# First weight blocks and first context tiles loaded by the sync engine behind the first inputs

## What was changed

The loads of weight blocks 0 and 1, issued by ScalarE before, and those of context tiles 0, 1 and 2, issued behind the stores of the first three groups of q before, are issued by the sync engine behind the loads of the weights of k and v: the two blocks and tile 0 ahead of x group 2, tiles 1 and 2 ahead of x group 3. `load_ct` itself is only moved up.

```diff
             for dst, src in ((wk_f, wk), (wv_f, wv)):
                 for a in range(C):
                     sp.dma_start(dst[32 * a:32 * a + 32, :, :], ...).then_inc(wkv_in, 16)
+            for n in range(2):
+                sp.dma_start(abs_bufs[n][:, :], w_ffn[n]).then_inc(abs_loaded[n], 16)
+            sp.wait_ge(pads_set, 1)
+            load_ct(0)
             load_x(2)
+            load_ct(1)
+            load_ct(2)
             load_x(3)
             sp.wait_ge(mask_set, 1)
...
             for s in range(B // XG):
                 store_q(s)
-                if s == 0:
-                    sp.wait_ge(pads_set, 1)
-                if s < CT_BUFS:
-                    load_ct(s)
...
             nc.scalar.activation(gate_t, gate_in, ACT.Tanh).then_inc(gate_done, 1)
-            load_abs(0)
-            load_abs(1)
             for s in range(B // XG):
                 q_high(s, (0, 1))
```

More of the change, by code:

```diff
@@ L352, in load_x, with load_ct @@
                 sp.dma_start(xt[s % 2][:, :, :], x[s * XG:(s + 1) * XG].rearrange("b q d -> q b d")).then_inc(x_in[s % 2], 16)
+            def load_ct(b):
+                if b >= CT_BUFS:
+                    sp.wait_ge(v_done, b - CT_BUFS + 1)
+                    sp.wait_ge(ctl_ready, b - CT_BUFS + 1)
+                sp.dma_start(ct[b % CT_BUFS][:, 0:C * SK], ctx_t[b].rearrange("(p c) s -> p (c s)", p=P)).then_inc(ct_in[b % CT_BUFS], 16)
             for k in range(XG):
```

## The program it belongs to

```
x = x + tanh(g_xattn) * attention(layernorm(x), ctx, ctx, mask, Wq, Wk, Wv, Wo)   # 16 heads, 4 kv heads, alibi
x = x + tanh(g_ffn)  * ffn(layernorm(x), w_gate, w_up, w_down, ln_weight)
# in ffn, for each of three weights of 2048 x 512:
s = 1 / clip(mean(|w|), 1e-5);  w_quantised = clip(round(w * s), -1, 1) / s
```

## The kernel as it stood

| | |
|---|---|
| time, median of 3 runs | 526.68 us (524.96 to 529.5) |
| span of the profiled execution | 526.5 us |
| TensorE busy | 472.9 us, 90% |
| VectorE busy | 368.2 us, 70% |
| ScalarE busy | 320.2 us, 61% |
| GpSimd busy | 231.1 us, 44% |
| bytes moved by DMA | 85.49 MB, mean 162 GB/s |
| chain that ended last | PE 54%, DMA 14%, ACT 12%, DVE 12%; DMA of context tiles 7% |
| context tile, 722 KB | 10.8 us from issue to landing, median of 16 |
| weight blocks 0 to 4, 1,024 KB | 8.0 us, median of 5 |
| store of q, 400 KB | 7.9 us, median of 16 |

### One profiled run, no edit

The page is one execution under the profiler, slowest core; times in us unless marked ns, Lnnn a source line. Parts: engine busy times, 40 slices in busy tenths (PEclk is TensorE's granted clock), DMA queues, the critical chain, the costliest instruction groups (busy, mean ns, idle before and its releaser), DMA issues.

```text
span 526.5 us, 8312 instructions
## 1 busy us (share of the span) xinstructions
PE 472.9 (90%) x2854; PEld 304.0 (58%) x2854; DVE 368.2 (70%) x674; ACT 320.2 (61%) x560; POOL 231.1 (44%) x250
## 2 busy tenths in 40 slices
PE   0799979998889898979899999888999999999966
PEld 0799979998875454545445545434454555555522
DVE  3887634464656698958788895387777777777762
ACT  1466627564545476646756766667777777777760
POOL 1000000000127777654536473147777677777630
PEclk9999999999798899989989999999999999999988
DMA  7889797999836969878768851012534333333223
GB/s 189 222 271 397 264 355 275 248 343 319 209 72 150 212 158 229 202 189 177 155 148 182 154 160 74 29 31 42 135 85 91 90 90 90 90 89 91 67 54 70
DMA packets 62833, 85.49 MB, mean 162 GB/s; under 512 B 37362, under 2 KB 48834, under 8 KB 61006
## 3 DMA queue, kind: packets, MB, share of 16 engines
q1 hardware_dynamic: 57614, 59.87, 45.7%
q0 software_dynamic: 3456, 12.58, 8.7%
q10 hardware_dynamic: 1728, 12.58, 6.8%
HBM read 57.94 MB, written 9.85 MB: 129 GB/s over the span
## 4 chain that ended last, share of the span: by engine, by line
PE 54%; DMA 14%; ACT 12%; DVE 12%; issue 5%; SPq 2%; POOL 0%; ACTq 0%; POOLq 0%; DVEq 0%
PE wide L1459 8%; DMA ct<-ctx_t 7%; PE bank L1381 6%; PE bank L1286 6%; PE bank L1369 6%; PE wide L1286 6%; PE wide L1355 5%; PE bank L1384 5%; PE bank L1327 5%; PE bank L1469 4%; DMA qs<-nm_t 4%; ACT p_t L724 3%; DMA wq_f<-wq 2%; DVE row_max L1020 1%; ACT sq_junk L846 1%
## 5 line engine op out<-in xcount | busy, mean ns | idle before, releaser
L1020 DVE TENSOR_REDUCE row_max<-wide 100x2 f32<-100x722 f32 x128 | 110.3, 902 | 29.5 <-PE wide L1355 28.9
L724 ACT ACTIVATE p_t<-bank 121x400 f32<-121x400 f32 x192 | 91.5, 506 | 59.4 <-PE bank L1369 56.6
L1459 PE MATMUL wide<-w_q,xq 128*128 128x512 bf16 x384 | 86.9, 380 | 2.7 <-DVE h L1137 2.4
L575 POOL TENSOR_TENSOR z<-h,lnw 128x512 f32<-128x512 f32 x48 | 61.1, 1275 | 15.1 <-DVE h L1137 14.5
L1459 PEld LDWEIGHTS wide<-w_q,xq 128*128 128x128 bf16 x384 | 35.5, 98 | 51.6 <-DVE h L1137 7.9
L1369 PE MATMUL bank<-qs,ks 103*121 103x400 f32 x144 | 53.0, 398 | 12.0 <-ACT p_t L724 5.7
L529 POOL DMA_DIRECT2D quant_in<-w_ffn x24 | 14.3, 597 | 102.1 <-PE bank L1327 95.6
L1327 PE MATMUL bank<-wv_f,ct 128*121 128x128 f32 x384 | 48.5, 287 | 3.7 <-DMA ct<-ctx_t 3.7
L1369 PEld LDWEIGHTS bank<-qs,ks 103*121 103x121 f32 x144 | 26.1, 189 | 44.3 <-issue 15.5
L1327 PEld LDWEIGHTS bank<-wv_f,ct 128*121 128x121 f32 x384 | 47.8, 198 | 4.3 <-DMA ct<-ctx_t 4.3
L967 DVE TENSOR_TENSOR ctl<-ct,cth 128x1445 fp32r<-128x1445 f32 x16 | 26.6, 1664 | 32.2 <-ACT cth L634 32.2
(11 more groups left out here) (160 smaller groups left out, 917.8 us busy)
## 6 DMA issues: line engine op xcount, KB each, us to landing
quant_in<-w_ffn POOLq DMA_DIRECT2D x24, 512.0 KB, 6.5
ct<-ctx_t SPq DMA_DIRECT2D x16, 722.0 KB, 10.8
abs_b<-w_ffn ACTq DMA_DIRECT2D x7, 1024.0 KB, 9.5
ks<-k_all SPq DMA_DIRECT2D x36, 181.0 KB
q_scratch<-qhl SPq DMA_DIRECT2D x16, 400.0 KB, 7.9
abs_a<-w_ffn ACTq DMA_DIRECT2D x5, 1024.0 KB, 8.0
qs<-q_scratch SPq DMA_DIRECT2D x12, 400.0 KB
xb<-x SPq DMA_DIRECT2D x12, 256.0 KB, 2.8
```

The costliest lines, as they stand in the source:

```text
L575: nc.gpsimd.tensor_tensor(z[par][0:rows, c], h[0:rows, c], lnw[0:rows, c], ALU.mult).then_inc(z_done, 1)
L724: nc.scalar.activation(p_t[:, j, :], bank[j % 2][0:KT, 0:HQ], ACT.Exp).then_inc(exp_done, 1)
L1020: nc.vector.tensor_reduce(row_max[b % 2][:, 2 * u:2 * u + 2], wide[u % 2][0:SQ, :, 0:SK], AX_X, ALU.max).then_inc(s_maxed, 1)
L1459: mm = nc.tensor.matmul(wide[j % 2][0:rows, m, :], xq[par][:, c, 0:rows], w_q[:, m * C + c, 512 * j:512 * j + 512], start=(c == 0), stop=( ...
```

## Forecast, written ahead of the run

TensorE was taken to bound the kernel, without a gap from 19 us until the first context tiles are split. Gain 0 and 1.5 us for x group 2's delay: 526.7 + 1.5 is 528.2 us, between 523.5 and 533.5.

## On the chip

The kernel now needs 2.7% more time.

| | before | after |
|---|---|---|
| time, median | 525.82 us (523.79 to 529.5, 4 runs) | 538.1 us (534.8 to 543.82, 4 runs) |
| ratio, 95% interval | | 1.0272, 1.0212 to 1.0332 |
| span of the profiled execution | 526.5 us | 542.0 us (its own time 543.82 us) |
| first projection matmul to first context step | 18.94 to 60.3 us: 41.4 us | 20.21 to 74.6 us: 54.4 us |
| first to last context step | 60.3 to 149.2 us: 88.9 us | 74.6 to 163.1 us: 88.5 us |

The change makes the kernel slower by 2.7%, and by 12.3 us between the medians of the table. The profiled execution after is the slowest of its four and a disturbed one, which the ratio leaves out and the medians of all four do not, so it is read by stretches, and its findings are held against the experiments. Its 15.5 us are 1.3 us of a later start, 13.0 us in the projection of q, 0.4 us less in the context steps, and 1.6 us behind them.

The account below looks back on a forecast made before the run.

Parts of the forecast that it names:

- No gain from having the tiles early: At the first context tiles: TensorE does not wait for them, and the fourth tile's issue stays put; gain on the path 0.
- A queue in front of x group 2, worth 1.5 us: In the q projection: group 2 queues behind 2.8 MB, lands near 30.5 us, and all later stages follow 1.5 us later.
- The third group left in the range: Behind x group 2: x group 3 and two more weight blocks meet a fuller queue; given no size, only the range.
- The strongest way to the other side, 522 us: DMA engines, full from 40 to 60 us, are relieved; the 3.4 us idle at the fourth tile and some behind shrink: 522 us.

## Looking back

### Why the prediction was wrong

The kernel took 538.1 us, a ratio of 1.0272 to the kernel before, and I had written 528.2 us, between 523.5 and 533.5.

**The main cause.** The early loads kept the DMA engines from the groups of x that the projection needs next. x group 2 was read at 36.39 us instead of 28.75, and group 3 at 51.28 instead of 39.74. The stretch from the first projection matmul to the first context step grew from 41.4 to 54.4 us, 13.0 us, beside 12.3 us in the medians. Most of it is the three context tiles: moved alone, they gave a ratio of 1.0354 (1.022 to 1.0488) and a stretch of 52.0 us; the two weight blocks moved alone gave 1.002 (0.9948 to 1.0092) and 43.2 us. In the kernel before, the blocks were issued at 20.9 us, when x group 2, issued at 16.23, was already moving; three quarters of its rows had moved by 22 us. The tiles had been issued at 35, 46 and 56 us, when x was in.

**No gain from having the tiles early.** This step held. The fourth tile waited as before behind the last stores of q: its load is 10.73 us of the chain that ended last, and was 10.69 before, and the context steps took 88.5 and 88.9 us.

**A queue in front of x group 2, worth 1.5 us.** The mechanism was right and this term too small: VectorE waited 5.91 us. I had taken group 2 to land near 30.5; it came at 36.4. The 2.8 MB ahead were through by 28 us, as I had taken them to be, but I had priced the 800 KB of x itself at 3 us, and they took over 8. Already in the kernel before, with x almost alone in flight (20 to 22 us), only 204 GB/s moved at a DMA share of 0.66, by which 0.82 MB need 4.0 us. From 28 to 36 us after the change, 0.78 MB of x moved, 97 GB/s, and 0.60 MB of tiles 1 and 2 beside it. The engines were not full then (a share of 0.68), and why x ran at half of its rate of before was not isolated. The page "DMA: Bandwidth & Descriptors" of the Trainium skill, in "Why a DMA increments its semaphore by 16 and not by 1", says that a transfer over 100 partitions is spread over 10 engines of the 16. x has 100 rows, and the share of 0.66 with x almost alone in flight agrees with it (10 of 16 are 0.63).

**The third group left in the range.** This is the step that failed. "The third group of x and two more weight blocks meet a fuller queue, which I leave in the range" should have been a term: group 3, issued at 28.80, took 22.46 us, and VectorE waited 5.02 us for it. Its rows began to move only at 37 us, behind those of tiles 1 and 2 in the same queue. Between 36.4 and 51.3 us the engines then moved 4.42 MB at 297 GB/s and a share of 0.94: weight blocks 2 and 3 (2.1 MB), stores of q (1.1 MB), x group 3 (0.8 MB) and the end of the tiles (0.4 MB). With group 3 issued ahead of tiles 1 and 2 the stretch was 48.1 us, 6.7 us over that of before, so this omission is about half of the 13.0 us; the other half came with group 2.

**The clock of TensorE.** The prediction priced a late group of x by the wait alone. TensorE was idle 5.8 us between 26 and 67 us, 0.2 us before. Behind its gaps the granted clock was 0.60 from 40 to 48 us and 0.65 from 55 to 60.5 us, a part of these stretches at 1.2 GHz instead of 2.4; it had been 1.00 up to 67 us before. The same 16 transposes of group 2 took 3.79 us against 1.54, those of group 3 3.80 us against 2.0, and 14 projection matmuls came 333 ns apart instead of 183, 2.1 us. That is 6.2 us. With 0.9 us more in the first 24 matmuls, ahead of these gaps, and 5.6 us of idle time it makes 12.7 of the 13.0 us. (A part of the transposes' time is waiting for tiles that VectorE was still normalising.)

**The strongest way to the other side, 522 us.** It did not happen. The engines were relieved later on (a share of 0.12 from 60.5 to 67 us), but nothing on the path was waiting for that: the fourth tile was not issued until 81.30.

**Order or bandwidth.** I had argued with the place in the queue. With x group 2 ahead of all the early loads and group 3 ahead of tiles 1 and 2, in the same queue, both groups came in time, and the loss moved to the first stores of q: ScalarE waited 5.54 us for its buffer, stretch 49.8 us, ratio 1.0158 (1.005 to 1.0265). But with the same loads on ScalarE's queue, and x alone on the sync queue, group 2 came at 36.26 us all the same, ratio 1.0232 (1.0115 to 1.0349): ScalarE's queue had 74.6% of the engines' time from 20 to 36 us, the sync queue 17.9%. The main page of the Trainium skill, "Trainium Kernel Development and Optimization", says under "Key Constraints" that the queues of the issuing engines run on the same 16 DMA engines and interleave, and that issuing from several saves only the time of issuing. This run agrees. So an early transfer delays what is in flight beside it as well as what stands behind it.

**What stays open.** The projection does not give the time by itself, as the context steps took from 79.3 to 88.9 us in the eight profiled executions. With x group 2 first and only tile 0 and the blocks early, the time was that of before (ratio 1.0043, 0.9982 to 1.0104): the projection took 5.4 us longer and the context steps 9.6 us less, 5.5 us by less idle time of TensorE and 4.1 us by shorter work, at a mean granted clock of 1.00 instead of 0.94. The clock behind one and the same gap varies: before the change TensorE waited 3.40 us for the fourth tile, and the 24 matmuls behind took 4.26 us, with the clock at 0.89 from 78 to 90 us; with the tiles alone moved it waited 3.35 us, the same 24 took 2.88 us, the clock stayed at 1.00, and the context steps took 82.5 us. What decides this, and how the tiles behind the fourth fall against the steps, was not isolated.

### What to carry to other kernels

Loading something earlier is free only while the DMA engines have room and nothing needed sooner is in flight or behind it; add up the bytes that each critical load will find ahead of it and beside it, on all queues, up to the last such load and not only the next. Price the critical load by the rate it reaches itself (x at 204 GB/s almost alone and at 97 GB/s beside the tiles, not at the 267 to 356 of stretches with larger rows in flight). And price a gap of TensorE with the slower clock that can follow it: here 5.6 us of idle time came with up to 6 us of slower work, while another gap of 3.4 us was followed by slower work in some kernels and not in others.

### What the runs showed of the hardware that was not expected

- A second queue gave no protection: with the early loads on ScalarE's queue (rows of 8 KB and 5.8 KB) and x on the sync queue (rows of 2 KB), both busy, 3.92 MB and 0.86 MB moved from 20 to 36 us, in 653 and 438 packets. The packets were shared far more evenly than the bytes.
- A transfer can run slowly while the engines are not full: x group 2 moved at 97 GB/s from 28 to 36 us after the change, at a DMA share of 0.68, and almost alone at 204 GB/s and a share of 0.66 before it.
- A gap of 3.3 to 3.5 us at the fourth context tile, found in six of the eight kernels (one profiled execution of each), was followed by a granted clock of 0.77 to 0.89 over some 12 us in four of them and of 1.00 in the two others.
- The start varies from execution to execution: the first projection matmul began at 18.07, 18.94, 18.99, 20.21, 20.57, 20.66, 21.12 and 22.63 us in eight profiled kernels whose first loads, through those of Wq and x group 1, are the same. (The changed loads are issued from about 13 us on; whether they have a part in the later of these starts was not tried.) This is why stretches are compared here and not times of day.
- The granted clock of a stretch can be 1.00 where matmuls run slow: from 18.9 to 22.4 us before the change it is 1.00, and yet the first ten projection matmuls are about 333 ns apart, as in the stretches after the gaps, and the later ones 183 ns.
